# Feed forward: the next group's four chunks of transposes, scaling and splitting, one chunk in each of four turns

## What was changed

The transposes, the scaling and rounding, and the low parts take a range of chunks. In place of all four chunks at one point, chunk 0 is transposed in turn 9, chunk 1 in turn 10, chunk 2 in turn 11 and chunk 3 in turn 12, each time between the two products; ScalarE and VectorE take one chunk in each of the turns 10 to 13. The instructions, their number and their buffers are the same. The helper `transpose` had a range of chunks already.

```diff
--- before.py
+++ after.py
@@ -235,10 +235,10 @@
                 last = pe.transpose(self.tp[c % 2][:, i * P:(i + 1) * P], self.xn[:, i, c * P:(c + 1) * P], self.ident[:])
             last.then_inc(s["turned"], 1)
 
-    def scale(self, act, g, par, used):
+    def scale(self, act, g, par, used, chunks=range(KC)):
 
         s = self.s
-        for c in range(KC):
+        for c in chunks:
             act.wait_ge(s["turned"], KC * g + c + 1)
             waits(act, s["low"], KC * g + c)
             act.activation(self.xf[:, c % 2, :], self.tp[c % 2][:], ACT.Identity, bias=self.cols[:, 1, c:c + 1],
@@ -248,9 +248,9 @@
                 waits(act, *used)
             act.activation(self.hi[par][:, c, :], self.xf[:, c % 2, :], ACT.Copy).then_inc(s["hi"], 1)
 
-    def low(self, dve, g, par):
+    def low(self, dve, g, par, chunks=range(KC)):
         s = self.s
-        for c in range(KC):
+        for c in chunks:
             dve.wait_ge(s["hi"], KC * g + c + 1)
             dve.tensor_tensor(self.lo[par][:, c, :], self.xf[:, c % 2, :], raw(self.hi[par][:, c, :]),
                               ALU.subtract).then_inc(s["low"], 1)
@@ -1779,8 +1779,8 @@
                         first(g, f + 1)
                     elif left:
                         first(g + 1, 0)
-                    if f == 9 and left:
-                        norm.transpose(pe, g + 1)
+                    if 9 <= f < 9 + KC and left:
+                        norm.transpose(pe, g + 1, range(f - 9, f - 8))
                     if isinstance(g.n, int) and g.n == 0:
                         pe.wait_ge(W2.s["lo"], 2 * f + 2)
                     second(g, f)
@@ -1795,8 +1795,8 @@
                 for f in range(FC):
                     if f == 5 and left:
                         norm.root(act, g + 1)
-                    if f == 10 and left:
-                        norm.scale(act, g + 1, 1 - g.par, (s["mm"], FC * g))
+                    if 10 <= f < 10 + KC and left:
+                        norm.scale(act, g + 1, 1 - g.par, (s["mm"], FC * g), range(f - 10, f - 9))
                     act.wait_ge(s["mm"], FC * g + f + 1)
                     waits(act, s["lo"], FC * g + f)
                     act.activation(hf[:, f % 2, :], fps[f % 2][:], ACT.Relu, bias=b1[:, f:f + 1]).then_inc(s["relu"], 1)
@@ -1816,8 +1816,8 @@
                     if f == 5 and left:
                         dve.wait_ge(s[f"y{1 - g.par}"], 16 * (g + 1).uses + 16)
                         norm.normalise(dve, g + 1, y[:, 1 - g.par])
-                    if f == 10 and left:
-                        norm.low(dve, g + 1, 1 - g.par)
+                    if 10 <= f < 10 + KC and left:
+                        norm.low(dve, g + 1, 1 - g.par, range(f - 10, f - 9))
                     dve.wait_ge(s["hi"], FC * g + f + 1)
                     dve.tensor_tensor(hl[:, f % 2, :], hf[:, f % 2, :], raw(hh[:, f % 2, :]), ALU.subtract)\
                        .then_inc(s["lo"], 1)
```

## The computation

```python
def _ln(x, s, b):
    m = jnp.mean(x, axis=-1, keepdims=True)
    v = jnp.mean((x - m) ** 2, axis=-1, keepdims=True)
    return (x - m) * jax.lax.rsqrt(v + EPS) * s + b
...
h = _ln(y, dec_n3_s, dec_n3_b)
y = y + (jax.nn.relu(h @ dec_ff1_w.T + dec_ff1_b) @ dec_ff2_w.T + dec_ff2_b)
```

## Baseline

| | |
|---|---|
| time, median of 3 | 2902.55 us (2902.49 to 2903.95) |
| the profiled execution | 2898.36 us, its span 2896.4 us |
| TensorE matmul busy | 2728.1 us (94%) |
| TensorE weight load busy | 1795.0 us (62%) |
| VectorE busy | 1601.3 us (55%) |
| ScalarE busy | 1243.6 us (43%) |
| GpSimd busy | 382.6 us (13%) |
| second product, L1769, `ff_o` x1536 | 379.6 us busy, 3.4 us of idle before |
| first product, L130, `ff_f` from `ff_ln_hi` x1024 | 340.1 us busy, 3.0 us of idle before |

### Profiler output for the unedited kernel

How to read it: one execution, slowest core, us unless ns; L and a number is a source line. 1 busy time by engine, 2 the same in 40 slices (tenths; PEclk the granted TensorE clock), 3 DMA queues, 4 the chain that set the end, 5 groups by cost and what they waited for, 6 DMA issues and landing times. The chain is left out here.

```text
span 2896.4 us, 40112 instructions
## 1 busy us (share of the span) xinstructions
PE 2728.1 (94%) x12704; PEld 1795.0 (62%) x12704; DVE 1601.3 (55%) x3867; ACT 1243.6 (43%) x2632; POOL 382.6 (13%) x470
## 2 busy tenths in 40 slices
PE   7999969999999999999999499889989999999998
PEld 6788844444444444444444277667768787787877
DVE  5554357777777777777775366467632222222211
ACT  2332114555555555555555244388832223223222
POOL 4000020000000000000000112088556000000000
PEclk9999969999999999999999799999999999999999
DMA  7655563222222222222220577455431000000000
GB/s 227 222 188 192 178 145 74 67 67 67 67 67 67 67 68 67 67 66 67 67 67 10 144 218 217 168 170 175 132 123 34 30 29 30 30 0 30 30 15 15
DMA packets 137533, 272.52 MB, mean 94 GB/s; under 512 B 24741, under 2 KB 54181, under 8 KB 132074
## 3 DMA queue, kind: packets, MB, share of 16 engines
q1 hardware_dynamic: 132106, 254.57, 30.7%
q0 software_dynamic: 5216, 15.33, 1.8%
HBM read 175.44 MB, written 99.98 MB: 95 GB/s over the span
## 5 line engine op out<-in xcount | busy, mean ns | idle before, releaser
L1067 ACT ACTIVATE sa_pr<-sa_st 128x512 f32<-128x512 f32 (+3 forms) x1280 | 610.4, 532 | 554.3 <-DVE sa_st L1130 313.7
L1035 PE MATMUL sa_ov<-sa_pr,sa_v 128*33 128x512 f32 (+3 forms) x2560 | 532.5, 537 | 0.0
L1116 DVE TENSOR_REDUCE sa_part<-sa_mp 128x1 f32<-128x512 f32 (+3 forms) x768 | 411.4, 582 | 112.6 <-PE sa_mp L1016 112.0
L1026 PE MATMUL sa_st<-sa_q,sa_k 97*128 97x512 f32 (+3 forms) x1280 | 440.2, 412 | 16.2 <-ACT sa_pr L1067 12.9
L1026 PEld LDWEIGHTS sa_st<-sa_q,sa_k 97*128 97x128 f32 x1280 | 216.2, 189 | 316.2 <-ACT sa_pr L1067 213.4
L1016 PE MATMUL sa_mp<-sa_k,sa_q 96*128 96x512 f32 (+3 forms) x1280 | 372.6, 385 | 26.1 <-DVE sa_mp L1094 20.2
L1769 PE MATMUL ff_o<-ff_w,ca_q 128*128 128x512 f32 x1536 | 379.6, 396 | 3.4 <-DVE ca_q L1822 3.4
L1113 DVE CUSTOM_DVE_ANT_0 sa_mp<-sa_mp,sa_ub 128x512 f32<-128x512 f32 (+3 forms) x512 | 317.5, 663 | 77.9 <-PE sa_mp L1016 67.0
L1822 DVE TENSOR_TENSOR ca_q<-ca_v,ca_q 128x512 fp32r<-128x512 f32 x128 | 93.2, 728 | 474.0 <-ACT ca_q L1805 474.0
L130 PE MATMUL ff_f<-ff_ln_hi,ff_w 128*128 128x512 f32 x1024 | 340.1, 393 | 3.0 <-DVE ff_ln_lo L255 3.0
L1769 PEld LDWEIGHTS ff_o<-ff_w,ca_q 128*128 128x128 f32 x1536 | 287.3, 188 | 74.4 <-DVE ca_q L1822 3.6
(11 more groups left out here) (190 smaller groups left out, 3248.7 us busy)
## 6 DMA issues: line engine op xcount, KB each, us to landing
sa_q<-scratch_q SPq DMA_DIRECT2D x96, 256.0 KB, 8.3
sa_k<-scratch_k SPq DMA_DIRECT2D x96, 256.0 KB, 8.9
scratch_q<-qkv_qst SPq DMA_DIRECT2D x32, 512.0 KB, 7.3
scratch_k<-qkv_qst SPq DMA_DIRECT2D x32, 512.0 KB, 5.7
scratch_q<-sao_qst SPq DMA_DIRECT2D x32, 512.0 KB, 2.9
ca_q<-scratch_q SPq DMA_DIRECT2D x32, 512.0 KB, 4.2
scratch_v<-qkv_vst SPq DMA_DIRECT2D x8, 1056.0 KB, 5.2
sa_v<-scratch_v SPq DMA_DIRECT2D x16, 528.0 KB, 13.1
```

The source lines that it names most:

```text
L1026: pe.matmul(st[bank(u, h)][:, 0:w], ks[n.par][:, h, kb * P:(kb + 1) * P], qs[n.par][:, h, g * GW + c0:(g + 1) * GW], start=True, stop=True ...
L1035: last = pe.matmul(ov[64 * h:64 * h + VW, c0:GW], vs[n.par][:, kb, h, :], pr[:, u % 4, h, 0:GW - c0], start=(u in opens), stop=(u in ends))
L1067: act.activation(pr[:, u % 4, h, 0:w], st[bank(u, h)][:, 0:w], ACT.Exp, scale=SCALE).then_inc(s["exp"], 1)
L1116: dve.tensor_reduce(to, tile, AX_X, ALU.max).then_inc(s["red"], 1)
```

## On the chip

The edit hardly moved the run time (-0.35%).

The change makes the kernel faster: a median of 2893.36 us (2889.93 to 2898.88) against 2902.52 us (2900.18 to 2904.94), 9.2 us less. The ratio is 0.9965, with a 95% interval of 0.9957 to 0.9974, which is 7.5 to 12.5 us.

A forecast was written before the change was run, and what follows sets the result against it. The prediction took TensorE's own instruction stream to bound the feed forward stage. Removing 11.3 us of stall less 1.7 us for products behind transposes saves 9.6 us, giving 2892.8 us, range 2890.0 to 2897.0.

The forecast's parts named there:

- The bound: Feed forward stage: TensorE's own instruction stream sets the time; ScalarE and VectorE each idle over 4 us an ordinary turn.
- The size of the wait: TensorE's transposes waiting for ScalarE to empty a PSUM tile: 1.61 us of stall in each of seven groups, 11.3 us.
- The cost of switching: Second product right behind transposes on TensorE: 0.08 us more, three more a group, 0.24 us a group, 1.7 us in all.
- strongest other way: TensorE switching between products and transposes costs about 0.5 us each; three extra switches eat the gain: 2903 us.
- The sum: Whole kernel: 11.3 us of stall less 1.7 us of switching penalty, 9.6 us saved; without the penalty 11.3.
- Nothing new waits: Turn with one chunk: low part needs some 4.1 us, while TensorE has 5.9 us of other work before needing it.

The follow-up runs named there:

- the run with a single gap of 1.65 us between full products: Against the changed kernel, all transposes in turn 9, its second product between chunks 0, 1 and 2, 3; ScalarE and VectorE take four in turn 10: 2906.27 us.

## Looking back

### Why the prediction was right, and where its terms were off

**The main cause.** The feed forward stage takes the tokens in groups of 512, and each group in 16 turns, one for each block of 128 hidden features. The kernel became 9.2 us faster (2902.52 to 2893.36 us, ratio 0.9965) because TensorE, whose stream sets the time of the feed forward stage, no longer waits for ScalarE to empty a PSUM tile between the transposes of a group. Seven groups held it 3.2 us each between the first transpose and the next product, 22.6 us; the four short batches that replace each of them hold it 0.35 us, 9.9 us in all; 28 products right behind transposes instead of 7 cost 1.8 us of that back. With transposes in two turns, two chunks each, which two tiles can take without a wait, the kernel took 2890.85 us against 2902.60 us, 7.8 to 17.4 us less: the same gain within its interval.

**The bound: right.** The prediction took the stage to be bound by TensorE's own stream, with over 4 us of idle a turn on ScalarE and VectorE. From the stage's first transpose to the end, the traces show 757.0 us before and 746.2 after, 10.9 us less before rounding, and the changed starts of TensorE's batches add up to the same 10.9 us.

**The size of the wait: right in kind, 1.4 us too small.** The prediction did not take the 7.9 us that the profile books as idle, but the starts: 3.29 us less four batches at 0.42 us, 1.61 us in seven groups, 11.3 us. The measured figure is 12.7 us, 22.6 us less 28 batches at 0.354 us. The 0.42 us was the last batch of a stalled series, start to start; a batch that follows a product directly takes 0.35 us. Against that, the one group read had 3.29 us where the median has 3.21.

**The cost of switching: right, and harmless.** It was put at 0.08 us for each of three extra products behind transposes in a group, 1.7 us; measured are 0.085 us each, 21 times, 1.8 us. But the batch ahead of a switch is shorter by about as much: transposes start 0.109 us apart, and the product's first matmul starts 0.028 us behind the last of them. So a batch of four takes 0.354 us and one of eight 0.790 us, and four batches and what their products take longer come to 4 x (0.354 + 0.085) = 1.76 us a group, two batches to 2 x (0.790 + 0.085) = 1.75 us. The stage took 746.2 us with four and 746.1 us with two. The prediction's strongest other way, some 0.5 us for each of three extra switches in a group, did not show. It was also added up wrongly: 21 switches at 0.5 us are 10.5 us, which against 11.3 us saved gives 2901.8 us and not 2903.

**The sum.** 12.7 - 1.8 = 10.9 us in the traces, where 11.3 - 1.7 = 9.6 was forecast (2902.55 less 9.6 is 2892.95, not quite the 2892.8 that was given); the medians differ by 9.2 us, with an interval of 7.5 to 12.5 us. 2893.36 us lies 0.6 us from the 2892.8 that were predicted. That it is so close is partly luck: by the traces the sum was 1.3 us too small, which the timed runs, with an interval of 5 us, do not resolve.

**Nothing new waits: right, and it was the step that could have failed.** The second product of each turn reads a low part, which VectorE forms from what ScalarE has rounded. The prediction gave the low part of a turn with one chunk 4.1 us from the transposes, and TensorE 5.9 us of other work. The trace has 4.04 us (2400.82 to 2404.86) and 5.96 us (2401.17 to 2407.13), so the low part was ready 2.27 us early. What the prediction did not see is how close this limit stood before, with all four chunks on ScalarE at the start of turn 10: turn 10's low part was ready only 0.77 us before TensorE read it. So it was not enough to take the wait away. With all transposes left in one turn but the second product put between the two pairs, the wait for a tile was gone and the kernel still took 2906.27 us, 3.7 us more than before, as TensorE now waited for turn 10's low part (15.0 us over the stage in place of 3.4). TensorE would have come 1.6 us earlier than before, and the low part came 0.9 us later, since ScalarE got its third chunk only behind the product. So it is part of the gain that ScalarE no longer takes all four chunks ahead of turn 10's ReLU.

**What the gain is not.** It does not come from one chunk a turn on ScalarE and VectorE. With the transposes in two turns and ScalarE's and VectorE's four calls all in turn 11, the kernel took 2891.75 us; in its trace ScalarE took the chunks two and two, 2.81 us of idle between them, so a real burst of four behind transposes without a wait was not tried. With ScalarE and VectorE spread over four turns and the transposes left together it took 2923.38 us, 20.8 us slower. The stage grew by 19.4 us: 8.7 us from the longer wait for a tile, 10.7 us from a lower clock at the end of it and behind it.

**Why two tiles.** The stage holds two tiles for the first product, four for the second and two for the transposes, each of 512 fp32 values a partition. The Trainium skill's page "PSUM — Partial Sum Buffer", in "Specifications (TRN2)", gives eight banks of 512 fp32 values a partition. By that the stage uses all of them, and a third transpose tile would have to be taken from a product; no run here tried that.

### What to carry to other kernels

When an engine that sets the time feeds more chunks through a ring of buffers than the ring holds, put real work of that engine between the chunks. Here as many chunks at a time as there are buffers were enough, and finer steps brought nothing more. Measure such a stall from start to start of the bounding engine's batches; the idle time in the profile was 7.9 us where 12.7 was to be had. Before a wait is removed, read how early the next thing comes that the engine will need: with a slack of 0.77 us behind a wait of 1.6 us the gain depended on moving the other engine's work too.

### What the hardware showed that was not expected

In the run with ScalarE spread and the transposes together, TensorE's granted clock was 1.00 through the stall, and stood at 0.67 in the 2 us in which its work began again and at 0.50 in the next 2 us; 12 matmuls took 4.0 to 4.4 us instead of 2.9, in all seven groups. Ahead of that TensorE had done only 16 transposes in 4.5 us, with idle gaps of 0.5 and 1.9 us. The kernel before had the same transposes in 3.3 us, with gaps of 0.5 and 0.7 us, and kept 1.00; so did the run with a single gap of 1.65 us between full products. A wait that grew by 1.2 us a group cost 2.8 us (19.4 us over seven groups). The two levels, 0.50 and 1.00, are 1.2 and 2.4 GHz; 0.67 is a stretch that had both. The Trainium skill's page "TensorE: Matmul & The Clock Gate", in "What's actually happening", names just these two states. The trace agrees: its clock stands at 0.50 or 1.00 and at nothing between. Whether the longer gap alone or the transposes around it brought the clock down was not separated.
